# Group 0 of a graph layer: a smaller share of degree sums on GpSimd, row statistics on ScalarE, the scale made earlier

**Profiler page.** How to read it: one execution, slowest core, us unless ns; L and a number is a source line. 1 busy time by engine, 2 the same in 40 slices (tenths; PEclk the granted TensorE clock), 3 DMA queues, 4 the chain that set the end, 5 groups by cost and what they waited for, 6 DMA issues and landing times.

```text
span 818.4 us, 15082 instructions
## 1 busy us (share of the span) xinstructions
PE 799.5 (98%) x4790; PEld 701.2 (86%) x4790; DVE 788.0 (96%) x777; ACT 483.1 (59%) x599; POOL 507.1 (62%) x275
## 2 busy tenths in 40 slices
PE   9899999999999999999999999999999999999997
PEld 8798878888898888888888888888888888888886
DVE  7899999999999999999999999999999999999996
ACT  4765556555566566666665656666666656666662
POOL 4555555555656656668765554669865565659770
PEclk9899999999999999999999999999999999999999
DMA  9998988888889999999998999999998999999981
GB/s 347 402 378 313 348 317 308 304 299 298 306 309 346 349 335 413 363 361 354 354 356 300 347 352 373 376 367 356 354 359 307 338 353 343 398 373 356 354 328 52
DMA packets 51755, 277.18 MB, mean 339 GB/s; under 512 B 4305, under 2 KB 18385, under 8 KB 18961
## 3 DMA queue, kind: packets, MB, share of 16 engines
q1 hardware_dynamic: 51728, 276.84, 92.3%
HBM read 272.63 MB, written 4.19 MB: 338 GB/s over the span
## 4 chain that ended last, share of the span: by engine, by line
PE 76%; DVE 10%; issue 6%; ACT 4%; DMA 2%; DVEq 1%; ACTq 1%; SPq 0%
PE sums L637 52%; PE sums L613 23%; DVE sums L465 3%; DVE adj_lo L447 3%; DMA adj_raw<-in_adj_dram 2%; ACT adj_hi L315 2%; ACT h_all L301 1%; DVE shift L430 1%; DVE stats L413 1%; PE sums L662 1%; ACT h_rounded L307 1%; PE sums L677 0%; DVE moments L419 0%; DVE x_sb L489 0%; ACTq L301 0%
## 5 line engine op out<-in xcount | busy, mean ns | idle before, releaser
L258 POOL TENSOR_TENSOR deg_pool<-deg_pool,adj_raw 128x512 f32<-128x512 f32 x252 | 487.9, 1936 | 215.1 <-DMA adj_raw<-in_adj_dram 210.6
L315 ACT ACTIVATE adj_hi<-adj_raw 128x1536 fp32r<-128x1536 f32 (+1 forms) x256 | 366.9, 1433 | 319.9 <-PE sums L637 241.0
L447 DVE TENSOR_TENSOR adj_lo<-adj_raw,adj_hi 128x1536 fp32r<-128x1536 f32 (+1 forms) x256 | 460.2, 1798 | 16.7 <-ACT adj_hi L315 14.4
L637 PE MATMUL sums<-adj_hi,h_fixed 128*128 128x512 f32 (+1 forms) x1536 | 415.1, 401 | 0.0
L613 PEld LDWEIGHTS sums<-h_all,adj_raw 128*128 128x128 f32 x2304 | 293.1, 192 | 34.3 <-issue 16.2
L613 PE MATMUL sums<-h_all,adj_raw 128*128 (+1 forms) x2304 | 301.9, 276 | 11.1 <-ACT adj_hi L315 11.1
L637 PEld LDWEIGHTS sums<-adj_hi,h_fixed 128*128 128x128 f32 x1536 | 266.9, 190 | 40.8
L465 DVE TENSOR_TENSOR sums<-adj_raw,sums 128x1024 f32<-128x1024 f32 (+1 forms) x248 | 285.1, 1150 | 0.0
L637 PE MATMUL sums<-adj_lo,h_fixed 128*128 128x512 f32 (+1 forms) x768 | 213.8, 385 | 1.7 <-DVE adj_lo L447 1.1
L637 PEld LDWEIGHTS sums<-adj_lo,h_fixed 128*128 128x128 f32 x768 | 139.7, 188 | 33.8 <-DVE adj_lo L447 6.0
L320 ACT ACTIVATE h_fixed<-h_all 128x256 fp32r (+1 forms) x256 | 102.7, 401 | 0.8 <-DVE h_all L437 0.8
(11 more groups left out here) (34 smaller groups left out, 74.1 us busy)
## 6 DMA issues: line engine op xcount, KB each, us to landing
adj_raw<-in_adj_dram SPq DMA_DIRECT2D x256, 1024.0 KB, 4.8
out_dram<-x_sb SPq DMA_DIRECT2D x3, 1024.0 KB, 8.5
x_sb<-in_x_dram SPq DMA_DIRECT2D x3, 768.0 KB, 11.9
out_dram<-x_sb SPq DMA_DIRECT2D x4, 256.0 KB, 2.3
x_sb<-in_x_dram SPq DMA_DIRECT2D x1, 384.0 KB, 6.0
x_sb<-in_x_dram SPq DMA_DIRECT2D x1, 256.0 KB, 3.0
x_sb<-in_x_dram SPq DMA_DIRECT2D x1, 0.5 KB, 9.3
```

Source lines behind the costliest of these rows:

```text
L258: nc.gpsimd.tensor_tensor(part, part, adj_cols, ALU.add).then_inc(pool_added, 1)
L315: nc.scalar.activation(adj_hi[:, s, 0:split_cols(g)], adj_raw[:, slot(g, i, k, RAW), 0:split_cols(g)], ACT.Copy).then_inc(hi_ready, 1)
L447: nc.vector.tensor_tensor(adj_lo[:, s, 0:cols], adj_raw[:, raw, 0:cols], adj_hi[:, s, 0:cols].bitcast(F32), ALU.subtract).then_inc(lo_read ...
L637: mm = nc.tensor.matmul(sums[:, SPLIT_BANK0 + b, 0:w], weights, moving[:, s, c:c + w], start=first and p == 0, stop=last and p == 2, skip_ ...
```

**Starting point.**

| what | us |
|---|---|
| median of 3 runs | 821.66 (820.09 to 824.37) |
| profiled execution, its own time | 820.23 |
| span of the profile | 818.4 |
| TensorE (PE) busy | 799.5 (98%) |
| VectorE (DVE) busy | 788.0 (96%) |
| ScalarE (ACT) busy | 483.1 (59%) |
| GpSimd (POOL) busy | 507.1 (62%) |

**Reference program.**

```python
def _layernorm(x, axis=-1, eps=1e-05):
    m = jnp.mean(x, axis=axis, keepdims=True)
    v = jnp.var(x, axis=axis, keepdims=True)
    return (x - m) / jnp.sqrt(v + eps)

# x: (8192, 128) float32, adj: (8192, 8192) float32
h = jnp.maximum(_layernorm(x, axis=-1), 0.0)
msg = jnp.matmul(adj.T, h)
inv_deg = 1.0 / adj.sum(axis=0)
inv_deg = jnp.where(jnp.isinf(inv_deg), 0.0, inv_deg)
out = x + msg * inv_deg[:, None]
```

**Modification.** In group 0 GpSimd adds the degrees of two blocks instead of four (VectorE the other eight of the ten). The row statistics of chunks 2 and later come from ScalarE: six Copy activations whose accumulators give the row sums, then six Square activations with the negative mean as bias, whose accumulators give the sums of squares; they write into the place of h that is filled later. VectorE makes the negative mean and the variance out of them, and GpSimd makes both rstd and shift. Chunks 0 and 1 keep the statistics on VectorE. The scale of a chunk is ready some three tiles before ScalarE uses it, and the Relu, the rounding and the residual of h come one tile later in the chunk than before. The rounding of adj and the fixing of h signal on two semaphores instead of one.

```diff
@@ -42,18 +42,21 @@
     PER_ROUND = BANK // P
     ROUNDS = 3
-    POOL_BLOCKS = 4
-    POOL_COLS = POOL_BLOCKS * P
+    POOL_BLOCKS = (2, 4, 4, 4)
     MAX_COLS = max(SPLIT) * P
     HEAD = TILES % RAW
     ITERS = TILES // RAW
     assert D == P and RAW == 6 and RING == 3 and HEAD == 4
     assert all(-(-s // PER_ROUND) == ROUNDS for s in SPLIT) and SPLIT_BANK0 + ROUNDS == WHOLE_BANK0
     assert all(n * WHOLE_BANKS == w and n * SUM_W <= BANK for n, w in zip(PER_BANK, WHOLE))
-    assert MAX_COLS - POOL_COLS == 2 * BANK and WHOLE_BANK0 + WHOLE_BANKS == DEGREE_BANK0
+    assert all((s - n) * P <= 2 * BANK for s, n in zip(SPLIT, POOL_BLOCKS))
+    assert WHOLE_BANK0 + WHOLE_BANKS == DEGREE_BANK0
     def split_cols(g):
         return SPLIT[g] * P
+
+    def pool_cols(g):
+        return POOL_BLOCKS[g] * P
     def round_blocks(g, r):
         return range(r * PER_ROUND, min((r + 1) * PER_ROUND, SPLIT[g]))
...
@@ -245,8 +255,8 @@
         @block.gpsimd
         def _(pool):
             def add_degrees(g, i, k):
-                part = deg_pool[:, g % 2, :]
-                adj_cols = adj_raw[:, slot(g, i, k, RAW), 0:POOL_COLS]
+                part = deg_pool[:, g % 2, 0:pool_cols(g)]
+                adj_cols = adj_raw[:, slot(g, i, k, RAW), 0:pool_cols(g)]
                 pool.wait_ge(adj_landed[slot(g, i, k, RAW)], 16 * uses(g, i, k))
                 if i is None and k == 0:
                     if g >= 2:
@@ -257,13 +267,16 @@
                     wait_back(pool, pool_added, g, i, k, 1)
                     nc.gpsimd.tensor_tensor(part, part, adj_cols, ALU.add).then_inc(pool_added, 1)
-            def chunk_rstd(i):
+            def chunk_scale(i):
                 wait_scale(pool, var_ready, i)
                 wait_scale(pool, relu_ready, i)
                 nc.gpsimd.tensor_tensor(rstd[:, :], var_eps[:, :], minus_half[:, :],
                                         ALU.pow).then_inc(rstd_ready, 1)
+                wait_scale(pool, rstd_ready, i)
+                nc.gpsimd.tensor_tensor(shift[:, :], neg_mean[:, :], rstd[:, :],
+                                        ALU.mult).then_inc(shift_ready, 1)
             nc.gpsimd.memset(identity[:, :], 0.0).then_inc(constants_set, 1)
             nc.gpsimd.memset(minus_half[:, :], -0.5).then_inc(constants_set, 1)
@@ -278,12 +291,12 @@
             for k in range(HEAD):
                 add_degrees(0, None, k)
                 if k == 2:
-                    chunk_rstd(0)
+                    chunk_scale(0)
             with pool.Fori(0, ITERS - 1) as i:
                 for k in range(RAW):
                     add_degrees(0, i, k)
                     if k == 0:
-                        chunk_rstd(i + 1)
+                        chunk_scale(i + 1)
             for k in range(RAW):
                 add_degrees(0, ITERS - 1, k)
             for g in range(1, GROUPS):
@@ -295,6 +308,23 @@
         @block.scalar
         def _(act):
+            def sum_rows(i, k0, k1):
+                t0 = chunk_tiles(i)[0]
+                for k in range(k0, k1):
+                    last = nc.scalar.activation(h_all[:, t0 + k, 0:D], x_sb[:, t0 + k, :], ACT.Copy,
+                                                accum_out=row_sum[:, k:k + 1])
+                if k1 == RAW:
+                    last.then_inc(sums_ready, 1)
+
+            def sum_squares(i, k0, k1):
+                t0 = chunk_tiles(i)[0]
+                for k in range(k0, k1):
+                    last = nc.scalar.activation(h_all[:, t0 + k, 0:D], x_sb[:, t0 + k, :], ACT.Square,
+                                                bias=neg_mean[:, k:k + 1],
+                                                accum_out=square_sum[:, k:k + 1])
+                if k1 == RAW:
+                    last.then_inc(squares_ready, 1)
+
             def normalise(i):
                 t0, n = chunk_tiles(i)
                 for k in range(n):
@@ -319,7 +349,7 @@
             def fix_h(g, i, k):
                 nc.scalar.activation(h_fixed[:, slot(g, i, k, RING), :, :],
                                      h_parts[:, tile_of(i, k), :, 0:D],
-                                     ACT.Copy).then_inc(hi_ready, 1)
+                                     ACT.Copy).then_inc(fixed_ready, 1)
             def round_and_fix(g, i, k):
                 round_adj(g, i, k)
@@ -345,20 +375,35 @@
                     nc.scalar.activation(split_sums[:, c:c + w], sums[:, SPLIT_BANK0 + r, 0:w],
                                          ACT.Copy).then_inc(split_copied, 1)
-            def iteration(g, i, next_h=False):
-
+            def iteration(g, i):
                 for k in range(RAW):
-                    if next_h and k == 2:
+                    round_and_fix(g, i, k)
+
+            def first_iteration(i, next_h=False, later_h=False):
+
+
+                for k in range(RAW):
+                    if k == 1:
+                        wait_chunk(act, h_ready, i)
+                    if next_h and k == 3:
                         wait_scale(act, shift_ready, i + 1)
+                    if next_h and k == 4:
+                        wait_chunk(act, relu_ready, i + 1)
+                    if later_h and k == 4:
+                        wait_scale(act, mean_ready, i)
+                    round_adj(0, i, k)
+                    if k == 1:
+                        fix_h(0, i, 0)
+                    if k > 0:
+                        fix_h(0, i, k)
+                    if later_h and k < 2:
+                        sum_rows(i + 2, 3 * k, 3 * k + 3)
                     if next_h and k == 3:
-                        wait_chunk(act, relu_ready, i + 1)
-                    if g == 0 and k == 0:
-                        wait_chunk(act, h_ready, i)
-                    round_and_fix(g, i, k)
-                    if next_h and k == 2:
                         normalise(i + 1)
-                    if next_h and k == 3:
+                    if next_h and k == 4:
                         round_h(i + 1)
+                    if later_h and k >= 4:
+                        sum_squares(i + 2, 3 * k - 12, 3 * k - 9)
             round_adj(0, None, 0)
@@ -372,9 +417,14 @@
             normalise(0)
             act.wait_ge(relu_ready, 2)
             round_h(0)
-            with act.Fori(0, ITERS - 1) as i:
-                iteration(0, i, True)
-            iteration(0, ITERS - 1)
+            act.wait_ge(x_landed[2], 16)
+            first_iteration(0, True, True)
+            for n, (i0, i1) in enumerate(stretches):
+                act.wait_ge(x_landed[3 + n], 16)
+                with act.Fori(i0, i1) as i:
+                    first_iteration(i, True, True)
+            first_iteration(ITERS - 2, True)
+            first_iteration(ITERS - 1)
             for g in range(1, GROUPS):
                 for k in range(HEAD):
                     if k == 2:
@@ -419,17 +469,27 @@
                     last = nc.vector.bn_aggr(moments[:, k, :], stats[:, k, :])
                 last.then_inc(moments_ready, 1)
-            def variance(i):
+            def head_scale(i):
+
                 wait_scale(dve, moments_ready, i)
+                if i > 0:
+
+                    wait_scale(dve, shift_ready, i - 1)
+                nc.vector.tensor_scalar(neg_mean[:, :], moments[:, :, 0], -1.0, None, ALU.mult)
                 nc.vector.tensor_scalar(var_eps[:, :], moments[:, :, 1], EPS, None,
                                         ALU.add).then_inc(var_ready, 1)
-            def offset(i):
-
-                wait_scale(dve, rstd_ready, i)
-                nc.vector.scalar_tensor_tensor(out=shift[:, :], in0=moments[:, :, 0], scalar=-1.0,
-                                               in1=rstd[:, :], op0=ALU.mult,
-                                               op1=ALU.mult).then_inc(shift_ready, 1)
+            def negative_mean(i):
+                wait_scale(dve, sums_ready, i - 2)
+
+                wait_scale(dve, shift_ready, i - 1)
+                nc.vector.tensor_scalar(neg_mean[:, :], row_sum[:, :], -1.0 / D, None,
+                                        ALU.mult).then_inc(mean_ready, 1)
+
+            def variance(i):
+                wait_scale(dve, squares_ready, i - 2)
+                nc.vector.tensor_scalar(var_eps[:, :], square_sum[:, :], 1.0 / D, EPS,
+                                        ALU.mult, ALU.add).then_inc(var_ready, 1)
             def chunk_h_lo(i):
                 t0, n = chunk_tiles(i)
@@ -440,7 +500,7 @@
             def split_adj(g, i, k):
                 s, raw = slot(g, i, k, RING), slot(g, i, k, RAW)
-                dve.wait_ge(hi_ready, 2 * unit(g, i, k) + 1)
+                dve.wait_ge(hi_ready, unit(g, i, k) + 1)
                 wait_back(dve, multiplied, g, i, k, RING)
                 cols = split_cols(g)
@@ -451,7 +511,7 @@
             def add_degrees(g, i, k):
                 part = degree_sums(g)
-                adj_cols = adj_raw[:, slot(g, i, k, RAW), POOL_COLS:split_cols(g)]
```

(68 more changed lines are left out.)

**Forecast.** PE, busy 98% of the span, sets the end; only its group 0 losses, at most 23 us, can be won. At 3.25 us per tile, 0.26 x 56 = 14.6 us less gives 807 us, range 799 to 818.

**Effect.** Faster: a run takes 2.6% less time than it did.

| kernel | median us | range | ratio to before, 95% interval |
|---|---|---|---|
| before | 821.92 | 820.09 to 824.37 | |
| after | 800.4 | 799.64 to 801.54 | 0.9736 [0.9713, 0.9759] |

The change takes 21.5 us off. The profiled execution of after has a span of 799.8 us, against 818.4. Its page, first and fourth part: busy time of each engine, and the chain that ended last.

What follows compares the result with a forecast made beforehand.

Steps and rivals of the forecast that it cites:

- Where the time is to be won: Group 0 only: PE's tile falls from 3.51 to 3.09 us, at most 0.42 us over about 56 tiles, 23 us.
- What loses it: Group 0: ScalarE waits 7.27 us for the shift, gives the next adj_hi late, and PE waits for that.
- The shift on GpSimd: Group 0: GpSimd makes the shift tiles ahead of its use, so ScalarE's 7.27 us wait should go.
- VectorE: Group 0: loses stats, moments and shift, 0.50 us per tile, gains about 0.27 of degree sum; ends near 3 us.
- GpSimd's smaller share: Group 0: VectorE adds 256 more columns, about 0.27 us; its 2.5 us subtractions beside GpSimd adds get rarer.
- ScalarE is the new tight place: Group 0: ScalarE's 2.21 us per tile plus 0.80 for twelve row activations makes 3.01, just under PE's 3.09.
- With ripple between the four engines I expect 3.25 us per tile: Group 0: a tile takes 3.25 us, gaining 0.26 over 56 tiles, 14.6 us less.
- The twelve row activations: ScalarE, group 0: 0.40 us each, 0.80 per tile; 0.1 us each for accumulator output would make ScalarE's total 3.2.
- The other side: Group 0: accumulating activations cost about 0.7 us each, ScalarE needs 3.6 us per tile, time 827 us; slower 0.06.

**Why the prediction was right, and where a step of it was off.**

The forecast was 807 us, range 799 to 818, faster; 800.4 was measured. The account in order:

- **Where the time is to be won.** Said: only in group 0, at most 0.42 us per tile from 3.51 to 3.09, 23 us over 56 tiles. Measured: group 0 ends at 210.3 instead of 230.1 us, 19.8 us earlier, and PE runs at 3.09 us per tile (103.37, 106.46, 109.55 us in the timeline after). Right.
- **What loses it.** Said: ScalarE's 7.27 us wait for the shift, once per chunk, which makes adj_hi late. The runs bear this out as the main cause, not as the whole: of the 2.5 us that PE lost in a chunk, 1.6 us came behind late adj_hi and 0.8 us behind VectorE's late adj_lo, which the prediction did not name. With the use of the scale, the rounding and the residual of h moved one tile later and nothing else changed, the kernel took 803.7 us, ratio 0.9755 [0.9701, 0.9808]: 19 of the 21.5 us. The wait isn't gone there. It is 2.9 us long, and adj_hi is ready 0.05 us before PE's weight loads for that tile start, in step with the other tiles.
- **The shift on GpSimd.** Said: made there, tiles ahead, it takes the wait away. Not so: what mattered is that it is read one tile later. With the later use, the kernel took 803.4 us with the shift on VectorE and 804.1 with it on GpSimd, which the intervals don't tell apart, and with it on GpSimd ScalarE still waited for it, up to 2.6 us a time. The wait is gone only with the statistics on ScalarE as well; in the full change the shift is ready 1.4 tiles before its use.
- **VectorE.** Said: it ends near 3 us per tile. It was busy 136.3 of 140 us, 3.01 us per 3.09 us tile. Right. What this buys was not foreseen: it is not needed for group 0 when ScalarE reads the scale one tile later, and what it brings shows in group 1. With the statistics put back on VectorE, and the rest of the change kept, the kernel took 804.7 us against 800.4; in the profiled executions group 0 ended at the same time, and group 1 took 195.0 us instead of 192.4. It is not work left over from group 0: by the group's fourth subtraction VectorE was level with the full change. After it, an instruction of 10 elements took 1.25 us beside a GpSimd add instead of 0.18, and the subtractions took 1.86 us in the mean instead of 1.80. What decides where GpSimd's adds fall in group 1 stays open. With the statistics on ScalarE and two blocks on GpSimd, but the scale read where it was read before, group 1 took 195.6 us all the same.
- **GpSimd's smaller share.** Said: VectorE's long subtractions get rarer. They do: 1.59 us in the mean after, against 1.81 before. With four blocks put back the kernel took 800.3 us, so this part has no effect in the full change. Alone, on the kernel before, it brought 817.3 us, ratio 0.9922. The Trainium skill, in "SBUF — State Buffer", section "Who interferes with whom", says that a VectorE instruction with two SBUF inputs contends with a GpSimd instruction that reads SBUF, and that one with at most one SBUF input does not, outside VectorE's two-port modes. By that rule, the trace agrees: the subtraction (both inputs in SBUF) took 1.81 us beside adds of 512 columns and 1.48 beside adds of 256, while the degree sum, with one input in PSUM, kept 0.95 us in every kernel in which it has 768 columns.
- **The step that was off: "ScalarE is the new tight place ... With ripple between the four engines I expect 3.25 us per tile: 0.26 x 56 = 14.6 us less".** The term was mis-sized. In the middle of group 0 a tile took 3.49 us before (36 tiles in 125.6 us) and 3.09 after, a gain of 0.40 us and not 0.26, and there was no ripple on PE: it was busy 139.8 of 140 us. Over the 56 tiles the 19.8 us make 0.35 each. The twelve row activations were taken at 0.40 us and feared at 0.5 with their accumulator output; they follow each other at 0.29 us (row sums: 99.19, 99.49, 99.78) and 0.39 us (squares: 109.80, 110.19, 110.57). The read of the accumulator has rows of its own of 0.19 us, but the next activation starts over it. The 0.40 us was that of the scaled Relus, longer instructions of 0.48 us each. The twelve take 4.1 us per chunk, so ScalarE needs 2.21 + 0.68 = 2.89 us per tile. It was busy 123.4 of 140 us, and waited 16.4 us of the rest for PE.
- **The other side.** Said: at 0.7 us for each accumulating activation ScalarE sets the pace, 827 us. They cost half of that.

The main cause, outright: before, ScalarE was made to wait for the next chunk's shift ahead of the third tile of a chunk, 7.3 us long, and PE and VectorE had no finished work left to cover that. Read one tile later, the same shift is in time: 803.7 us instead of 822.9, with nothing else changed than that the rounding and the residual of h moved with it.

VectorE is the other half of this loop, for the shift stands in its queue and it waits for adj_hi in turn. Means per tile over 36 successive tiles, from the start of VectorE's 13th subtraction to that of its 49th, in us:

| kernel | time per tile | VectorE busy | VectorE idle | subtraction, mean | whole kernel |
|---|---|---|---|---|---|
| before | 3.49 | 3.31 | 0.18 | 1.83 | 821.9 |
| two blocks on GpSimd alone | 3.38 | 3.10 | 0.27 | 1.48 | 817.3 |
| scale read one tile later, alone | 3.10 | 3.10 | 0.00 | 1.63 | 803.7 |
| statistics on ScalarE alone | 3.22 | 3.11 | 0.11 | 1.73 | 809.2 |
| statistics on ScalarE and two blocks | 3.11 | 3.00 | 0.11 | 1.56 | 803.6 |

A lighter VectorE isn't enough: with two blocks on GpSimd alone it is busy 3.10 us per tile, as with the later use, but the wait stays and the tile takes 3.38 us. The later use also shortened the subtractions, by 0.20 us in the mean, beside GpSimd adds of the same size. No run parts this from the idle time that went with it. Nor was the later use the only cure: with the wait left where it was, but the statistics on ScalarE and two blocks on GpSimd, group 0 ran nearly at PE's pace. (The two kernels with the statistics on ScalarE also round a chunk's first adj tile before they wait for the residual of h; that order alone was worth 3 us.) Each cure takes most of the same loss, so they don't add up.

**What to carry to other kernels.**

Where an engine waits for a small result out of another engine's queue, first try to read that result one step later: it cost a few changed loop indices here and brought 19 of 21.5 us. When several remedies act on one wait, measure each alone and each taken away, for four blocks put back cost nothing in the full kernel and 5.6 us in the one that reads the scale where it was read before. And look past the stage that is changed: with the later use alone, in the profiled execution, group 1 gave back 3.9 of the 18.5 us that group 0 had won, though nothing in its program had changed.

**What the runs showed of the hardware.**

A GpSimd add holds up tiny VectorE instructions too. With 6 elements per partition, var_eps took 161 ns in the mean; GpSimd stood idle then, waiting for it. The negative mean, a TENSOR_SCALAR on as many elements with one input in SBUF, took 0.69 us beside adds of 256 columns and 1.24 us beside adds of 512. Where it comes right ahead of var_eps, with GpSimd idle too, it took 158 ns. Groups by line and form, 40 to 180 us, of after, then of after with four blocks, then of the kernel with the shift on GpSimd, the later use and the statistics on VectorE:

```profile
L486 DVE TENSOR_SCALAR neg_mean<-row_sum 128x6 f32<-128x6 f32 x7 | 4.8, 686 | 0.6
L491 DVE TENSOR_SCALAR var_eps<-square_sum 128x6 f32<-128x6 f32 x8 | 1.3, 161 | 0.0
```

```profile
L486 DVE TENSOR_SCALAR neg_mean<-row_sum 128x6 f32<-128x6 f32 x7 | 8.7, 1236 | 0.6
```

```profile
L476 DVE TENSOR_SCALAR neg_mean<-moments 128x6 f32<-128x6 f32 x8 | 1.3, 158 | 0.0
```

An activation with an accumulator output costs ScalarE its own length here, 0.29 us for a row sum, and the read of the accumulator adds nothing. What it may cost is an overlap: the scaled Relus, which have no such output, are 0.48 us long each, and six of them take 2.41 us, one every 0.39. Rows of after: two row sums and the reads of their accumulators, each read overlapped by the next sum; then the group of the Relus.

```profile
99.19 0.29 ACT L314 ACTIVATE h_all<-x_sb  x1
...
99.39 0.19 ACT L314 ACTIVATION_READ_ACCUMULATOR h_all<-x_sb 128x1 f32 x1
99.49 0.29 ACT L314 ACTIVATE h_all<-x_sb  x1
...
99.69 0.19 ACT L314 ACTIVATION_READ_ACCUMULATOR h_all<-x_sb 128x1 f32 x1
```

```profile
L331 ACT ACTIVATE h_all<-x_sb,shift,rstd x42 | 16.8, 480 | 0.0
```
